# Queries computed transposed in a gated cross-attention kernel: weight blocks stationary, split one group earlier

### Which function is being tuned?

```python
def reference(x, ctx, mask, g_xattn, g_ffn, W_q, b_q, W_k, b_k, W_v, b_v, W_o, b_o, W1, b1, W2, b2, Wr, br):
    # x (16, 100, 512), ctx (16, 722, 512), 16 heads of 32
    q = layernorm(x)
    Q = (q @ W_q.T + b_q)      # heads: (16, 16, 100, 32)
    K = (ctx @ W_k.T + b_k)
    V = (ctx @ W_v.T + b_v)
    scores = where(mask, -inf, einsum('bhqd,bhkd->bhqk', Q, K) / sqrt(32))
    out = einsum('bhqk,bhkd->bhqd', softmax(scores), V)
    x = x + tanh(g_xattn[0]) * (out @ W_o.T + b_o)
    f = layernorm(x)           # then a mixture of 8 experts, top 2 by f @ Wr + br
    return x + tanh(g_ffn[0]) * moe(f)   # experts 512 -> 2048 (gelu) -> 512
```

### What does the change do?

The product of the queries now has blocks of W_q as weights and the normalised input as the moving operand, and so writes the queries transposed: for each of four blocks of 128 output rows, 12 products of 100 columns, 48 in all. The four transposes, their use of the bank ("QT"), ScalarE's copy and its buffer `qs` are gone. VectorE's split reads the product and stands in the second group (g = 1) between the second and the third maximum, not in the third. The bank is free for the next use, the gate product "rm", when the split has ended.

```diff
-T_MID = ["xT", "op", "bc0", "rT", "Q", "rm", "bc1", "pos", "QT", "bc2", "bc3"]
+T_MID = ["xT", "op", "bc0", "rT", "Q", "rm", "bc1", "pos", "bc2", "bc3"]
...
-        qs = sb("qs", [LQ, D])
...
-                freed_by = {"xT": (xt_lo, b + 2), "Q": (qs_ready, b + 2), "QT": (qt_step, N_QT * (b + 2)),
+                freed_by = {"xT": (xt_lo, b + 2), "Q": (qt_step, N_QT * (b + 2)),
...
                 t_use(b, kind, "Q")
-                n = 0
-                for c in range(DC):
-                    for x, w in ((xth, wqh), (xth, wql), (xtl, wqh)):
-                        last = pe.matmul(pt[0:LQ, 0:D], x[:, c, :], w[:, c, :], start=(n == 0), stop=(n == 3 * DC - 1))
-                        n += 1
-                last.then_inc(t_ready, 1)
-
-            def q_transposes(b, kind, nxt):
-
-                wait(pe, qs_ready, nxt + 1)
-                t_use(b, kind, "QT")
-                for c in range(DC):
-                    last = pe.transpose(pt[:, c * LQ:(c + 1) * LQ], qs[:, c * P:(c + 1) * P], ident[0:LQ, 0:LQ])
+                for g in range(NG):
+                    n = 0
+                    for c in range(DC):
+                        for x, w in ((xth, wqh), (xtl, wqh), (xth, wql)):
+                            last = pe.matmul(pt[:, g * LQ:(g + 1) * LQ], w[:, c, g * P:(g + 1) * P], x[:, c, :],
+                                             start=(n == 0), stop=(n == 3 * DC - 1))
+                            n += 1
                 last.then_inc(t_ready, 1)
...
-                    if g == 2 and more:
-                        q_transposes(b, kind, b + 1)
...
-                    if g == 1 and more:
-                        q_copy(b, kind)
...
             def q_split(b, kind, nxt):
-                dve.wait_ge(t_ready, t_index(b, kind, "QT") + 1)
+                dve.wait_ge(t_ready, t_index(b, kind, "Q") + 1)
 
                 wait(dve, qb_ready, NG * nxt)
...
+                    if g == 1 and more:
+                        q_split(b, kind, b + 1)
                     if g == 2 and more:
-                        q_split(b, kind, b + 1)
                         key_lo(b + 1, g // 2, 1, 1 - par)
```

More of the change, by code:

```diff
@@ L57 @@
 U8 = mybir.dt.uint8
-T_PRO = ["xT", "Q", "QT", "bc3"]
-T_0 = ["xT", "op", "bc0", "Q", "bc1", "QT", "bc2", "bc3"]
-T_MID = ["xT", "op", "bc0", "rT", "Q", "rm", "bc1", "pos", "QT", "bc2", "bc3"]
+T_PRO = ["xT", "Q", "bc3"]
+T_0 = ["xT", "op", "bc0", "Q", "bc1", "bc2", "bc3"]
+T_MID = ["xT", "op", "bc0", "rT", "Q", "rm", "bc1", "pos", "bc2", "bc3"]
 T_LAST = ["op", "bc0", "rT", "rm", "bc1", "pos", "bc2"]
@@ L247, in attention_phase @@
         ln1_step, ln1_pow, xt_hi, xt_lo = sem("ln1_step"), sem("ln1_pow"), sem("xt_hi"), sem("xt_lo")
-        qs_ready, qt_step, m_used = sem("qs_ready"), sem("qt_step"), sem("m_used")
+        qt_step, m_used = sem("qt_step"), sem("m_used")
         xres_ready, x1_ready, ln2_step, ln2_pow = sem("xres_ready"), sem("x1_ready"), sem("ln2_step"), sem("ln2_pow")
@@ L605, in tensor @@
                 second(k)
-            q_transposes(0, "pro", 0)
             second(UK)
@@ L662, in x_hi @@
                 act.activation(xth[:, :, :].rearrange("p c q -> p (c q)"), pt[:, 0:DC * LQ], ACT.Copy).then_inc(xt_hi, 1)
-            def q_copy(b, kind):
-                act.wait_ge(t_ready, t_index(b, kind, "Q") + 1)
-                act.activation(qs[:, :], pt[0:LQ, 0:D], ACT.Copy).then_inc(qs_ready, 1)
             def gate_copy(b, kind, prev):
@@ L771, in scalar @@
                 unit(0, 0, k, 0)
-            q_copy(0, "pro")
             split_ctx(1, 0)
```

### What does the profiler show before the change?

How to read it: one execution, slowest core, us unless ns; L and a number is a source line. 1 busy time by engine, 2 the same in 40 slices (tenths; PEclk the granted TensorE clock), 3 DMA queues, 4 the chain that set the end, 5 groups by cost and what they waited for, 6 DMA issues and landing times.

```text
span 1918.6 us, 37631 instructions
## 1 busy us (share of the span) xinstructions
PE 1742.0 (91%) x13506; PEld 1408.8 (73%) x13507; DVE 982.5 (51%) x2157; ACT 856.0 (45%) x1485; POOL 1059.2 (55%) x787
## 2 busy tenths in 40 slices
PE   6999999999999999999999972999999999999990
PEld 5677667667777667767766751988999899898880
DVE  3555566566566566566656673234323342433425
ACT  3444445445555454444544450345344453544420
POOL 2354555554555465455455462567565585766764
PEclk9999999999999999999999985999999999999995
DMA  5221222223123123123122033345344364544545
GB/s 201 80 62 38 91 80 70 69 69 95 44 69 99 39 69 103 36 77 95 58 81 69 14 115 130 127 156 194 134 157 143 125 205 167 186 159 147 194 119 180
DMA packets 103422, 208.37 MB, mean 109 GB/s; under 512 B 11344, under 2 KB 62224, under 8 KB 102652
## 3 DMA queue, kind: packets, MB, share of 16 engines
q1 hardware_dynamic: 90364, 173.96, 28.1%
q0 software_dynamic: 10880, 28.34, 4.8%
q10 hardware_dynamic: 2048, 4.33, 0.7%
HBM read 149.03 MB, written 57.54 MB: 108 GB/s over the span
## 4 chain that ended last, share of the span: by engine, by line
PE 78%; DVE 9%; issue 6%; ACT 5%; DMA 2%; POOL 1%; DVEq 0%; POOLq 0%; ACTq 0%; SPq 0%
PE ph L1368 17%; PE py L1381 6%; PE py L1380 6%; PE py L1382 6%; PE pa L372 5%; PE psc L474 5%; PE pa L374 4%; PE pa L373 4%; PE pa L364 4%; PE pt L509 4%; PE po L489 3%; PE pa L365 3%; PE pa L366 3%; PE pt L422 2%; ACT prob L682 2%
## 5 line engine op out<-in xcount | busy, mean ns | idle before, releaser
L1530 POOL TENSOR_TENSOR wl<-wraw,wh 128x1024 fp32r<-128x1024 f32 x172 | 409.0, 2398 | 172.7 <-ACT wh L1410 168.2
L1465 DVE CAST hh<-ph 128x384 fp32r<-128x384 f32 x176 | 98.2, 558 | 406.5 <-ACT ph L1425 406.5
L1081 POOL TENSOR_TENSOR acc<-prob 122x800 f32<-122x800 f32 x64 | 121.8, 1902 | 305.9 <-ACT prob L682 304.5
L682 ACT ACTIVATE prob<-prob,mkey 122x400 f32<-122x400 f32 x384 | 217.2, 619 | 113.8 <-DVE prob L810 113.8
L1368 PE MATMUL ph<-xh,wh 128*128 128x384 f32 (+1 forms) x704 | 224.4, 319 | 10.9 <-issue 10.9
L1425 ACT ACTIVATE ph<-ph,b 128x384 f32<-128x384 f32 x176 | 97.6, 554 | 301.8 <-PE ph L1368 301.6
L810 DVE TENSOR_TENSOR prob<-psc,shift 122x400 f32<-122x400 f32 x256 | 134.9, 569 | 178.2 <-PE psc L474 177.8
L1368 PE MATMUL ph<-xh,wl 128*128 128x384 f32 (+1 forms) x704 | 224.1, 318 | 0.0
L1368 PE MATMUL ph<-xl,wh 128*128 128x384 f32 (+1 forms) x704 | 223.5, 317 | 0.0
L364 PE MATMUL pa<-ch,wkh 128*128 128x366 f32 x512 | 193.0, 377 | 32.6 <-DVE kl L820 19.1
L1380 PE MATMUL py<-wh,hh 128*128 128x512 f32 x464 | 183.4, 395 | 2.6 <-DVE hl L1467 2.6
(11 more groups left out here) (183 smaller groups left out, 3959.7 us busy)
## 6 DMA issues: line engine op xcount, KB each, us to landing
wraw<-in_W SPq DMA_DIRECT2D x176, 512.0 KB, 4.4
expert_slots<-zero SPq DMA_DIRECT2D x32, 1024.0 KB, 9.7
craw<-in_ctx SPq DMA_DIRECT2D x16, 732.0 KB, 5.5
craw<-in_ctx SPq DMA_DIRECT2D x16, 712.0 KB, 5.4
xr<-expert_slots SPq DMA_DIRECT2D x10, 768.0 KB
expert_slots<-y POOLq DMA_DIRECT2D x7, 768.0 KB, 4.0
xn<-in_x SPq DMA_DIRECT2D x16, 200.0 KB
x<-in_x SPq DMA_DIRECT2D x16, 200.0 KB
```

The lines of the kernel that those rows point to most:

```text
L682: act.activation(prob[0:KT, t, :], prob[0:KT, t, :], ACT.Exp, bias=mkey[:, bass.ds(NT * b + t, 1)], scale=SCALE).then_inc(p_ready, 1)
L1530: pool.tensor_tensor(wl[j % RING][:, :, :], wraw[(j // 2) % RAW][:, :, j % 2, :], f32(wh[j % RING][:, :, :]), ALU.subtract).then_inc(e_lo, 1)
```

### How fast was the old version?

| | us |
|---|---|
| median of 3 runs | 1921.84 |
| lowest, highest | 1921.05, 1922.92 |
| the profiled execution | 1920.14 |
| its span | 1918.6 |
| PE busy | 1742.0 (91%) |
| VectorE busy | 982.5 (51%) |
| ScalarE busy | 856.0 (45%) |
| GpSimd busy | 1059.2 (55%) |
| PE's share of the chain that ended last | 78% |
| VectorE's share of that chain | 9% |

### What was expected?

TensorE was taken to bound the stretch, through query product and gate product. 14 x (4.7 - 0.35) = 61 us, about 4 us for prologue and first batch and 11 us of clock: 1921.8 + 76 = 1998 us, range 1970 to 2022.

### Faster or slower?

New time over old: 1.0612, so slower.

The changed kernel took 2039.14 us (median of 4 runs, 2035.21 to 2043.18) against 1921.44 us before: ratio 1.0612, 95% interval 1.059 to 1.0634. It is 118 us slower; 1998 us, 1970 to 2022, had been forecast.

The account below looks back on a forecast made before the run.

Parts of the forecast that it names:

- the direction: Whole kernel: slower by over 0.2% with chance 0.94, within 0.2% 0.03, faster by over 0.2% 0.03.
- the gate product decides: Middle batches: the gate product waits for the split, moves from 442.23 to about 446.95, +4.7 us, and delays the end.
- the cost of the loads: Query product: 48 products of 100 columns at 65 to 111 ns per weight load, 3.1 to 5.3 us, against 3.02 us.
- the longer products disappear inside: Middle batches: the longer query product is hidden in the gate product's +4.7 us delay; GpSimd's laying ends at 445.28.
- the clock: After an idle PE gap of 2.5 us or more: half clock for about 3 us costs 1.6 us, half counted, +11 us.
- the transposes: Third group: removing four transposes, 0.56 us long with their pipeline tail, saves about 0.35 us of PE per batch.
- The sum: 14 middle batches x (4.7 - 0.35) = 61 us, prologue and first batch about +4 us, clock +11 us: 76 us.

### Why was the prediction right in direction and fell short in size?

The main cause of the outcome is the rewritten product: 48 short matmuls with a weight load each, in place of 12 wide ones. They take 5.5 us at full clock instead of 3.0, and TensorE's clock falls to half within them or shortly behind them in every middle batch of the changed kernel. With ScalarE's copy and the late split kept, so that the gate product waits neither for GpSimd's laying nor for the split, this product alone brings the kernel from 1918.8 to 2014.9 us. With three wide projection matmuls put after every twelve of the short ones, the same work in another order, that kernel stays at 2.4 GHz there and takes 1957.7 us. So the clock is the largest part: about 50 of these 57 us, as the interleaving itself brings the kernel before 7 us. At full clock and without a wait the new product costs 43 us (1957.7 against 1914.5 us with the same interleaving). The changed kernel goes from 2039.1 to 1958.9 us in the same way, which also covers the wait for the split.

**Right: the direction, and that the gate product decides.** It was forecast that the gate product, which now waits for the split of the queries, would start 4.7 us later in each batch. In one batch compared row by row it starts 8.80 us after the product's start instead of 3.79 us, +5.0 us, and on average of the 14 middle batches it is +5.35 us. With the early split alone and the old product, it is +4.9 us, by the path that was forecast, and the kernel takes 2026.1 us.

**Right: the cost of the loads.** The forecast was 3.1 to 5.3 us for 48 products, 65 to 111 ns each, from loads of 100 columns 87 ns apart. The upper end, which is 87 ns scaled to 128 columns, is what came; no row stood behind the lower one. At full clock the products start 112 ns apart, and four blocks of twelve with projections between take 5.36 us against 2.99 us for the old product. The Trainium skill, page "TensorE: Matmul & The Clock Gate", section "LDWEIGHTS (loading the stationary operand)", gives a load P / 1.2 ns for P columns, from which I estimate 107 ns for 128 columns; the trace agrees within 5 ns while the clock is full, and has 213 ns at half clock. Turning the product round kept the number of multiplications but made each loaded block serve 100 columns instead of 512, and 48 loads instead of 12.

**Half right: "the longer products disappear inside" the wait for GpSimd's laying.** At full clock they do: in four of 14 batches the product takes 5.5 us. Slowed, it takes 7.0, 8.1 and 7.5 us in three successive batches, and the laying ends 6.8 us after the product's start, as forecast (445.28 - 438.44). So the product, not the laying, releases the split in nine of 14 batches; with a second pair of buffers, which takes the wait for the laying away, the kernel still takes 2035.4 us. That the delay came out near the forecast 4.7 us is in part luck: in most batches the slowed product happens to end where the laying does or up to 1.3 us later.

**The step that failed: the clock.** The forecast took "half clock for about 3 us", counted half of its cost, 0.8 us in each batch and 11 us in all, and blamed an idle gap of PE. Measured are 140 us at half clock over 12 batches against 14 before, 10.5 us more in each. The cost after the gate product alone is 2.4 us in the batch compared: from there to the weighing of values takes 6.13 us instead of 3.73 (+2.5 us on average). The place was wrong too: in ten of 14 batches the fall comes within the product, in the batch compared after 3.8 us in which PE and the weight loads were busy without a break. It comes as well with no gap behind the product, when ScalarE copies the queries out and the split stays late (2014.9 us, 106 us at half clock over 12 batches). A gap also does it: with the old product and the early split PE idles 4.4 us, and then 106 us are at half clock too. The two causes don't add: 96 us for the new product alone, 107 us for the early split alone, 118 us together. The longer product lies inside the wait, and the stretch from the gate product to the weighing of values, partly at half clock in each of the three kernels, grows by 2.0, 2.2 and 2.5 us on average.

The same page of the Trainium skill, section "What's actually happening", calls the two levels the busy and the idle state of a gate that follows PE's recent activity. The fall in the gap agrees: PE was busy 0.23 of 4.50 us there. The fall inside the product doesn't look like it: the profile has PE busy there without a break, and a PE that is busy in the profile didn't keep its clock. Busy there says only that one matmul overlapped the next, with modelled ends: the new product passed 100 columns every 0.11 us, the old one 512 every 0.23 us.

**The smaller step that failed: the transposes.** Taking them out was to give 0.35 us per batch. It gave nothing. The rows that show it are, before (L447 is the first pair of maxima, right ahead of the transposes, and L364 the first matmul of the key projections behind them that waits):

```profile
456.14 0.34 PE pm L447
...
459.20 0.43 PE pa L364
```

and after (now L440 and L363):

```profile
500.69 0.34 PE pm L440
...
503.74 0.44 PE pa L363
```

3.06 us then and 3.05 us now. PE waits there for VectorE's low part of the keys, and the transposes lay inside that wait, which grew from 14.3 to 18.6 us, over 28 waits in both kernels.

**The sum.** Forecast were 5.15 us per batch (4.7 - 0.35 + 0.8), measured 77.45 - 69.4 = 8.0 us; 14 times the difference is 40 us, which is what the forecast fell short by (2039 - 1998 = 41 us). On average of the 14 batches 5.35 + 2.5 = 7.9 of the 8.0 us lie between the product's start and the weighing. The 2.9 us that the forecast lacked per batch are 1.7 of clock behind the gate product (2.5 against 0.8), 0.65 of delay ahead of it (5.35 against 4.7, most of it the product slowed by the clock) and 0.35 for the transposes, which leaves 0.2.

What stays open: what exactly in the short products lets the clock fall. The runs show that it doesn't take a gap behind them and that wide matmuls between them prevent it; whether the few columns of each, the loads or both decide wasn't tried apart. In the 3 us ahead of the product PE idles about 0.5 us in the kernel before as well (busy 2.56 of 3.04 us), and there the clock stays up.

### What carries over to other kernels?

Before turning a product round, count the columns that each loaded weight block serves: where they stream faster than the next block loads, the loads set the pace, and a long row of such matmuls can cost the clock of everything that follows it. Put wide independent matmuls between them; they also cover what the result has to wait for. That limits the loss and doesn't turn it round: in the same interleaved order the old product takes 1914.5 us and the new one 1957.7 us. When a copy is removed that frees a shared buffer early, look for everything that waited for it, and price the clock after any new gap, not only the gap.

### What did the runs show of the hardware that was not expected?

- With PE and the weight loads both busy the whole time, the granted clock fell from 1.00 to 0.50 in the middle of 48 products of 100 columns at 0.11 us each, in ten of 14 batches of the changed kernel, and stayed there for 10 to 14 us, also through V projections of 512 columns spaced 0.43 us. At half clock the products were 0.21 us apart.
- The same 48 products in four blocks, with three matmuls of 512 columns after each, kept 1.00 over 8.9 us at a load busy share of 7.69 of 8.90 us.
- With a gap of 4.4 us in each batch the clock fell inside the gap in all 14 middle batches, and most of the 6.5 us behind it ran at half clock (0.54 granted).
